# Attention of one layer, with its heads piped one behind the other over the batch entries

## The diff under test

The Fori loop over entries is gone. Each engine now runs an unrolled sequence of slots, one for each head of each entry; in slot s the query-side scores and the row maximum of head s are made, and 20 heads behind it the key-side scores and the exponential of head s - 20. All else is put into the slots by tables: (slot, place) gives a kind of work, its index and the entry it is for, relative to the current one. The query-side scores have banks 0 to 2 and the key-side scores banks 3 to 5 (both triples serve the query side in the first 16 slots, and the key side in the last 16); banks 6 and 7 go round for all other work. The mask of the key side is no longer a matmul: GpSimd sets the masked part of the exponentials to zero by two affine selects for each head. The weighted values are packed by transfers, 16 rows for each head, into two tiles of 128 full partitions; the sums of the softmax go through DRAM to a shape of 128 x 64, are inverted there, go back to DRAM, and are read in spread over 16 partitions each. The output projection sums over two groups in place of four. The stack transfers are cut in four by heads. The first stack lies in x1's place, so each entry's rows of x1 are loaded for the attention into x_b, and all of x1 is loaded again near the end.

```diff
+ATTEND_PE = {
+    (1, 0): [("max_turn", 0, -1)],
+    (2, 0): [("outputs", 2, -2)],
+    (2, 2): [("mix", 0, -3)],
+    (3, 2): [("project", 3, 1)],
+    (4, 2): [("mix", 1, -3)],
+    (6, 0): [("outputs", 3, -2)],
+    (7, 0): [("values", 0, 1)],
+    (7, 2): [("values", 1, 1)],
+    (9, 0): [("turn", 0, 2)],
+    (10, 0): [("outputs", 0, -1)],
+    (10, 2): [("turn", 1, 2)],
+    (11, 2): [("project", 0, 2)],
+    (12, 2): [("outputs", 1, -1)],
+    (14, 0): [("project", 1, 2)],
+    (15, 2): [("project", 2, 2)],
+}
...
+ATTEND_POOL = {
+    (1, 0): [("mid", 1, 1)],
...
+    (2, 1): [("mid", 2, 1)],
...
+    (8, 1): [("v_copy", 0, 0)],
...
+ATTEND_SP = {
+    (4, 0): [("sums", 2, 0)],
+    (5, 0): [("parts", 1, 3), ("stack", 3, 2), ("sums", 3, 0)],
+    (7, 0): [("parts", 2, 3), ("parts", 3, 3), ("by_row", 0, 0), ("shares", 0, 0)],
+    (8, 0): [("rows", 0, 5)],
+    (9, 0): [("spread", 0, 0)],
+    (10, 0): [("stack", 0, 3), ("sums", 0, 1)],
+    (12, 0): [("stack", 1, 3)],
+    (13, 0): [("stack", 2, 3)],
+    (14, 0): [("maxima", 0, 2), ("sums", 1, 1)],
+    (15, 0): [("parts", 0, 4)],
+}
+FIRST_SLOT, LAST_SLOT = -72, 167
...
+    PROBS = 6
+    LAG = HEADS + 4
...
+    SIDE = (6, 7)
...
+        stack0 = x1[0:KROWS].rearrange("p t d -> p (t d)").bitcast(BF16).rearrange("p (w h t) -> p w h t", w=2, h=HEADS)
+        stack = [[stack0[:, 0], stack0[:, 1]], [stack1[:, 0], stack1[:, 1]]]
...
-        block_max = probs[:, PROBS - 1, 0:HEADS * (SCORES // P)].rearrange("p (h c) -> p h c", h=HEADS)
...
+        def query_banks(a):
+
+            return 3 * (a % 2) if a < HEADS else 0
+
+        def key_banks(v):
+
+            return 3 * (v % 2) if v >= UNITS - HEADS else 3
...
+                def stack_up(b, g):
+
+                    sp.wait_ge(parts_out, 64 * (b + 1))
+                    if b >= 2:
+                        sp.wait_ge(by_key, HEADS * (b - 2) + QUAD * (g + 1))
+                    for w, of in enumerate((PARTS_Q, PARTS_K)):
+                        for r, p in enumerate(of):
+                            sp.dma_start(stack[b % 2][w][r * HEAD:(r + 1) * HEAD, g * QUAD:(g + 1) * QUAD, :],
+                                         parts_dram[w, p, b, g * QUAD * HEAD:(g + 1) * QUAD * HEAD]
+                                         .rearrange("(h d) t -> d h t", d=HEAD)).then_inc(stacked[g], 16)
...
+                def pack(b, g):
+
+                    sp.wait_ge(ao_ready, 4 * b + g + 1)
+                    if b >= 2:
+                        sp.wait_ge(side_full, full_at("mix", b - 2, 1))
+                    for j in range(QUAD):
+                        at = (g % 2) * QUAD * HEAD + j * HEAD
+                        sp.dma_start(packed[at:at + HEAD, b % 2, g // 2, :], ao[32 * j:32 * j + HEAD, g, :])\
+                            .then_inc(ao_out[g], 16)
+                    sp.dma_start(sums_dram[b, g * QUAD:(g + 1) * QUAD, :], ao[HEAD::32, g, :]).then_inc(ao_out[g], 16)
+
+                def sums_by_row(b):
+                    for g in range(QUADS):
+                        sp.wait_ge(ao_out[g], AO_DMAS * (b + 1))
+                    sp.dma_start(sums[:], sums_dram[b].rearrange("h (s t) -> (h s) t", s=P // HEADS))\
+                        .then_inc(sums_landed, 16)
+
+                def shares_to_dram(b):
+                    sp.wait_ge(inverted, b + 1)
+                    sp.dma_start(shares_dram[b].rearrange("h (s t) -> (h s) t", s=P // HEADS), sums[:])\
+                        .then_inc(shares_out, 16)
+
+                def shares_spread(b):
+                    sp.wait_ge(shares_out, 16 * (b + 1))
+                    if b:
...
+                for s in range(FIRST_SLOT, LAST_SLOT):
+                    prep(ATTEND_SP.get((s % HEADS, 0), ()), s // HEADS)
...
+                def select(v):
+
+                    pool.wait_ge(exp_done, v + 1)
+                    row = probs[:, v % PROBS, :]
+                    three = bass.AP(row.tensor, row.offset, [list(row.ap[0]), [512, 3], [1, P]])
+                    nc.gpsimd.affine_select(out=three, in_=three, compare_op=ALU.is_ge, fill=0.0, base=0,
+                                            pattern=[[0, 3], [1, P]], channel_multiplier=-1).then_inc(selected, 1)
+                    last = probs[:, v % PROBS, AT[3]:AT[3] + P]
+                    nc.gpsimd.affine_select(out=last, in_=last, compare_op=ALU.is_ge, fill=0.0, base=0,
+                                            pattern=[[1, P]], channel_multiplier=-1).then_inc(selected, 1)
+
...
+                def head_max(a):
+                    b, h = a // HEADS, a % HEADS
+                    dve.wait_ge(by_query, a + 1)
+                    if b >= 2 and h == 0:
+                        dve.wait_ge(neg_ready, SEQ_TILES * (b - 1))
+                    nc.vector.tensor_reduce(block_max[:, b % 2, h, :],
+                                            scores(query_banks(a)).rearrange("p (c n) -> p c n", n=P), AX_X,
+                                            ALU.max).then_inc(maxed, 1)
+
...
+                def invert(b):
+                    dve.wait_ge(sums_landed, 16 * (b + 1))
+                    nc.vector.reciprocal(sums[:], sums[:]).then_inc(inverted, 1)
+
+                def share(b, k):
+                    dve.wait_ge(spread, 16 * KT * (b + 1))
+                    for g in (2 * k, 2 * k + 1):
+                        dve.wait_ge(ao_out[g], AO_DMAS * (b + 1))
+                    to = packed[:, b % 2, k, :]
+                    nc.vector.tensor_tensor(to, to, shares[:, k, :], ALU.mult).then_inc(scaled, 1)
+
...
+                def exponential(v):
+                    act.wait_ge(by_key, v + 1)
+                    if v >= PROBS:
+                        act.wait_ge(side_full, full_at("outputs", *divmod((v - PROBS) // QUAD, QUADS)))
+                    nc.scalar.activation(probs[:, v % PROBS, :], scores(key_banks(v)), ACT.Exp).then_inc(exp_done, 1)
+
+                def weighted(b, g):
+                    act.wait_ge(side_full, full_at("outputs", b, g))
+                    if b:
+                        act.wait_ge(ao_out[g], AO_DMAS * b)
...
+                def take(kind, b, i):
+
+                    n = USE[kind, b, i]
+                    taken.append(n)
+                    assert taken == list(range(n + 1)), (kind, b, i)
+                    if n >= 2:
+                        pe.wait_ge(*read(*IN_ORDER[n - 2]))
+                    return bank(kind, b, i)
 
...
+                def query_scores(a):
+
+                    b, h = a // HEADS, a % HEADS
+                    q, k_ = stack[b % 2]
+                    pe.wait_ge(stacked[h // QUAD], 16 * 12 * (b + 1))
+                    if a >= HEADS:
+                        pe.wait_ge(maxed, a)
+                    elif a >= 2:
+                        pe.wait_ge(maxed, a - 1)
+                    at = 0
+                    for qt in QUERY_TILES:
+                        col, n = at % 512, (qt + 1) * P
+                        to = ps[:, query_banks(a) + at // 512, :]
+                        nc.tensor.matmul(to[:, col:col + n], q[0:KSTACK, h, qt * P:(qt + 1) * P], k_[0:KSTACK, h, 0:n],
+                                         start=True, stop=False)
+                        m = nc.tensor.matmul(to[:, col + n - P:col + n], identb[:], mask_q[:], start=False, stop=True)
+                        at += n
+                    m.then_inc(by_query, 1)
+
+                def key_scores(v):
+
+                    b, h = v // HEADS, v % HEADS
+                    q, k_ = stack[b % 2]
+                    pe.wait_ge(max_stacked, 48 * (b + 1))
+                    if v == 0:
+                        pe.wait_ge(maxed, HEADS)
+                    elif v < UNITS - HEADS:
+                        pe.wait_ge(exp_done, v)
+                    elif v == UNITS - HEADS:
+                        pe.wait_ge(maxed, UNITS)
                     else:
-                        pe.wait_ge(full_ready, 8 * b + 2 * n - 2)
-                    for k in range(KT):
-                        m = nc.tensor.matmul(ps[:, SIDE[n % 2], :], w[:, k, g * P:(g + 1) * P], ynT[:, k, :], start=(k == 0),
-                                             stop=(k == KT - 1))
-                    m.then_inc(proj_done, 1)
...
+                def outputs(b, g):
+                    pe.wait_ge(selected, 2 * (HEADS * b + (g + 1) * QUAD))
+                    pe.wait_ge(v_copied, 4 * b + g + 1)
+                    to = take("outputs", b, g)
+                    for kt in range(SEQ_TILES):
+                        for j in range(QUAD):
+                            h = g * QUAD + j
+                            m = nc.tensor.matmul(to[32 * j:32 * j + 32, kt * P:], v_ones[:, kt, h, :],
+                                                 probs[:, (HEADS * b + h) % PROBS, AT[kt]:AT[kt] + COLS[kt]],
+                                                 start=(kt == 0), stop=(kt == SEQ_TILES - 1))
+                    m.then_inc(side_full, 1)
...
+                def mix(b, half):
```

(195 more changed lines are left out.)

506 lines of the change are left out of this document (276 added, 230 removed).

## The program it belongs to

```python
# x: the output of the delta-rule block, (8, 512, 256)
y = layernorm(x)
xn = rmsnorm(y, w_ln1)
q, k, v = (xn @ W.T reshaped to (b, s, 16 heads, 16)  for W in (Wq, Wk, Wv))
attn = einsum('bqhd,bkhd->bhqk', q, k) / sqrt(16)
attn = softmax(where(causal, attn, -inf))
h = einsum('bhqk,bkhd->bqhd', attn, v).reshape(b, s, 256)
y = y + h @ Wo.T
# then the mixture of experts on rmsnorm(y, w_ln2), and out = x + y + moe
```

## Baseline

| | |
|---|---|
| time, median of 3 runs | 2044.8 us (2041.49 to 2047.85) |
| the profiled execution: its own time / its span | 2045.27 us / 2043.2 us |
| PE, DVE, ACT, POOL busy in the span | 1607.8, 1214.5, 767.1, 507.7 us |
| granted TensorE clock, mean | 0.873 |
| attend's first transfer issued | 741.3 us |
| first row maximum of entry 0 / of the last head of entry 7 | 804.3 / 1354.8 us |
| last matmul of attend starts | 1407.5 us |

### Profiler output for the unedited kernel

The page is one execution under the profiler, slowest core; times in us unless marked ns, Lnnn a source line. Parts: engine busy times, 40 slices in busy tenths (PEclk is TensorE's granted clock), DMA queues, the critical chain, the costliest instruction groups (busy, mean ns, idle before and its releaser), DMA issues. The chain is left out here.

```text
span 2043.2 us, 35632 instructions
## 1 busy us (share of the span) xinstructions
PE 1607.8 (79%) x13018; PEld 1049.7 (51%) x13019; DVE 1214.5 (59%) x1876; ACT 767.1 (38%) x1446; POOL 507.7 (25%) x479
## 2 busy tenths in 40 slices
PE   4669889888989952779779779776669999999920
PEld 2346565565666731455445445444555666666610
DVE  3867986996897645776776666654682222222223
ACT  3436555545645521424424424423302323332300
POOL 2702622622542323110110110002401111111056
PEclk9769889989979976889889889887559999999965
DMA  3010011002000036515615614603411111111135
GB/s 52 1 22 12 11 24 26 12 17 35 15 12 20 26 114 93 91 37 63 94 38 58 94 41 54 94 2 138 151 51 44 46 46 44 44 46 46 36 101 156
DMA packets 95098, 107.57 MB, mean 53 GB/s; under 512 B 8940, under 2 KB 86520, under 8 KB 94968
## 3 DMA queue, kind: packets, MB, share of 16 engines
q1 hardware_dynamic: 82944, 82.61, 19.7%
q0 software_dynamic: 6528, 17.83, 3.2%
q10 hardware_dynamic: 5496, 5.27, 0.9%
HBM read 70.69 MB, written 34.60 MB: 52 GB/s over the span
## 5 line engine op out<-in xcount | busy, mean ns | idle before, releaser
L2144 DVE TENSOR_TENSOR experts_silu<-ps,experts_sig 128x512 f32<-128x512 f32 x72 | 49.8, 692 | 322.2 <-ACT experts_sig L2095 322.2
L1461 DVE TENSOR_REDUCE attend_probs<-ps 128x10 f32<-128x1280 f32 x128 | 182.4, 1484 | 32.8 <-PE ps L1627 32.8
L1491 DVE RECIPROCAL ps<-ps 128x512 f32<-128x512 f32 x32 | 107.7, 3366 | 115.4 <-PE ps L1682 115.4
L1558 ACT ACTIVATE attend_probs<-ps 128x1280 f32<-128x1280 f32 x128 | 151.6, 1235 | 56.1 <-PE ps L1655 54.1
L538 POOL TENSOR_TENSOR delta_o_rms<-delta_o_rms,minus_half 128x16 f32<-128x16 f32 x32 | 97.6, 3051 | 298.5 <-DVE delta_o_rms L1149 242.7
L2012 POOL DMA_INDIRECT experts_x_in<-xn_by_token,row_token x72 | 68.3, 949 | 376.6 <-PE ps L2025 320.2
L1625 PE MATMUL ps<-attend_k_stack,attend_q_stack 96*128 96x512 bf16 (+3 forms) x512 | 113.5, 304 | 59.8 <-DMA attend_k_stack<-parts 35.4
L1653 PE MATMUL ps<-attend_q_stack,attend_k_stack 99*128 99x512 bf16 (+3 forms) x512 | 126.3, 331 | 40.8 <-DMA attend_q_stack<-attend_max_rows 36.0
L1400 POOL CAST attend_part<-attend_full 128x512 bf16<-128x512 f32 x32 | 27.3, 887 | 461.6 <-DVE attend_full L1446 461.6
L2035 PE MATMUL ps<-w_gate,experts_xT 128*128 x288 | 137.4, 600 | 0.7 <-issue 0.7
L2051 PE MATMUL ps<-w_down,experts_hT 128*128 x576 | 136.2, 380 | 0.4 <-issue 0.4
(11 more groups left out here) (254 smaller groups left out, 3448.9 us busy)
## 6 DMA issues: line engine op xcount, KB each, us to landing
parts<-attend_part SPq DMA_DIRECT2D x32, 384.0 KB, 3.3
attend_q_stack<-parts SPq DMA_DIRECT2D x48, 256.0 KB, 8.6
attend_k_stack<-parts SPq DMA_DIRECT2D x48, 256.0 KB, 18.0
y_by_expert<-experts_y SPq DMA_DIRECT2D x72, 128.0 KB, 1.7
delta_x_in<-in_x SPq DMA_DIRECT2D x32, 128.0 KB, 5.4
delta_x_res<-in_x SPq DMA_DIRECT2D x32, 128.0 KB
x_by_token<-delta_x_res SPq DMA_DIRECT2D x32, 128.0 KB
x<-x_by_token SPq DMA_DIRECT2D x8, 512.0 KB, 7.1
```

Of the source, the lines that this page charges most:

```text
L1461: nc.vector.tensor_reduce(block_max[:, h, :], ps[:, bank:bank + 3, :].rearrange("p a n -> p (a n)")[:, 0:SCORES] .rearrange("p (c n) -> p ...
L1491: nc.vector.reciprocal(ps[:, SIDE[1], :], ps[:, SIDE[1], :]).then_inc(recip_done, 1)
L1558: nc.scalar.activation(probs[:, h % PROBS, :], ps[:, bank:bank + 3, :].rearrange("p a n -> p (a n)")[:, 0:SCORES], ACT.Exp).then_inc(exp_d ...
```

## Timing with the edit

The kernel now needs 7.8% less time.

The changed kernel takes 1887.6 us (median of 4 runs, 1884.51 to 1888.74), against 2046.3 us for the kernel before in the same comparison: a ratio of 0.9225, 95% interval 0.9204 to 0.9246. It is 159 us faster; 1925 us with a range of 1885 to 1975 was predicted. The profiled execution has a span of 1887.0 us, and the block of attention is where it differs: from its first transfer to the first activation of the routing block it was 1410.2 - 741.3 us long and is now 1254.8 - 741.3, 155 us less.

The account below looks back on a forecast made before the run. Attention was taken as bound by its order of work, not one engine. Overlapped, 57 us to the first head, 47, 392, 34 and 16 give 546 us against 668, 122 less, or about 1925 us; range 1885 to 1975.

Parts of the forecast that it names:

- attention was bound by its order of work: Attention, 604.7 us: no single engine bounds it; phases wait for maxima, exponentials and the seam; an entry takes 75.2 us.
- TensorE at about 48 us an entry: TensorE's busy time in attention: 60.8 us an entry, less 12.8 for key masks and some 8 for other work, put at 48.
- An entry of 56 us: Steady entries of attention: light and heavy slots mixed over 16 slots give 56 us an entry, 7 x 56 = 392.
- a slot to be 2.7 us at the least: Slots of attention: scores 0.80 us, reduction 1.48 and handoffs make about 2.7; with projection or output group 3.1 to 5.4.
- The first 16 slots: Start of attention, after the way to the first head: the first 16 slots take 47 us.
- The first head: Way into attention: some 57 us to the first head, 63.3 before.
- The end: End of attention: 34 us for 20 trailing heads, 16 for the chain of transfers, share and last projection.
- Transfers as the risk: SP's queue: about 80 transfers, 38 us of issue an entry; late stacks could mean 80 us entries, about 2100; slower 0.03.

## Afterwards

### Why the prediction was right, and where it was too small

**The main cause.** The largest single part of the 159 us, about half, comes from interleaving the two phases of attention, the query-side heads of one entry with the key-side heads of an earlier one, which keeps TensorE busy and its clock up. Putting the phases apart again in the changed kernel, with the same work and the query side still an entry ahead, made it 85.6 us slower (1973.2 us, 64.8 us for an entry in place of 50.6). Of these 85.6 us, 13.3 are waits for pieces of the stack, which this kernel's tables, made for the interleaved order, send for too late. In the changed kernel an entry is 50.6 us long in the steady part and TensorE is busy for 47.4 of 51 at a granted clock of 1.00; before it was 75.2 us, with 60.9 busy of 75 at 0.93.

A comparison from the other side says less. The kernel before with its spreading matmuls, its reciprocals and half of its projection gone and its seam (the way of the maxima between the phases) taken out as well, the phases still in turn, took 1985.7 us. That is 89 us more than the changed kernel with its masks on TensorE (1896.9 us), which does about that work. But 50.6 us of it are waits for the next entry's stack, which the changed kernel sends for an entry ahead, and 13.5 are the longer way to the first head (64.2 and 50.7 us, by the traces). About 25 us are left there for the interleaving and all else.

These two windows, of the kernel before and of the changed one, are each about an entry:

```profile
954.00:1029.00 75.00, 60.86 (x468) 36.96 (x467) 51.94 (x60) 29.59 (x39) 7.27 (x11) 0.93 0.42 64
```

```profile
931.00:982.00 51.00, 47.40 (x388) 28.41 (x384) 38.17 (x56) 29.89 (x36) 21.05 (x47) 1.00 0.47 130
```

TensorE's busy time fell by 13.5 us and its idle time from 14.1 to 3.6 us. With the phases apart again in the changed kernel TensorE was busy for 54.07 us of a 64.82 us entry, for the same matmuls, at a clock of 0.89. So about half of the 13.5 us, at the least, is less work, and the rest came with the higher clock of the interleaved order.

**That attention was bound by its order of work, waiting for maxima, for exponentials and in the seam: right, but for the size of one wait.** TensorE stood idle for 118.2 us in the 604.7 of the kernel before: 63.3 in the seam, 24.4 for the maxima of single heads, 18.6 for the chain of the softmax sums, and only 10.6 for exponentials. All these waits are less than the gain of 159 us, so a part of it is busy time: less work, at a higher clock. Work taken out in the old order gave little: the reciprocals, 108 us of VectorE, gave 14 us; with the spreading matmuls and half of the projection as well, 46 us; with GpSimd's selects in place of the masks, only 28 us, since TensorE then waited 31.2 us for these selects. The seam between the phases, where TensorE waited 7.9 us an entry for the maxima to be split, transposed and stacked, gave 53.5 us when it alone was left out. But seam and work together gave 57 us, not 100: the transfers of the next stack, which had landed under the seam, became the next wait, 50.6 us at the seven turns of entries. No single wait or piece of work that was taken out alone accounts for the gain.

**TensorE at about 48 us an entry: the number right, in part by luck.** It was 47.4. The forecast took 12.8 us an entry off for the masks and 8 for the other work, which leaves 40, and put 48 by judgment, as matmuls overlap. The masks were 3.8 us of TensorE's busy time in an entry (50.82 with them, 46.98 without). The clock had no term in the forecast: at 0.89, with the phases apart, the same work kept TensorE busy for 54.1 us.

**An entry of 56 us: the step that was too large.** The forecast had taken a slot to be 2.7 us at the least and up to 5.4 us where an output group and a projection meet. The first was right: the light slots start 2.62 us apart, 0.8 of scores, 1.49 of reduction and 0.33 for both handoffs. But the heavy ones took 2.9 to 3.7 us in the steady entries, and only 46 times in the whole stage did TensorE wait for a maximum, for 46.6 us. The clock, 1.00 in the steady part where it had been 0.92, had no term here either. From the first maximum of the second entry to the last maximum the seven entries took 353 us (827.3 to 1180.6) and not 392, 39 us less. That is the term behind most of the 37 us between 1925 and 1888; the measured time lies 3 us inside the fast end of the range, 1885.

**The smaller terms.** The first 16 slots took 34.7 us (792.6 to 827.3) and not 47: the query side has both triples of banks there, which was in the code and not in the sum. The first head came after 51.6 us (57 forecast). The end was longer: the last exponential ended at 1222.4 us, 42 us after the last maximum began (34 forecast), and the last sums, shares and projection took until 1254.8, 32 us (16 forecast); before the last projection TensorE waited 17.6 us for the sums and shares on their way through DRAM. The start (18 us less) and the end (24 more) nearly cancel. With the 39 us of the entries the misses add up to 33 us, and the forecast had rounded its sum up by 2.

**Transfers as the risk: it did not come.** The 80 or so transfers an entry took SP some 0.4 to 0.6 us each at the median of their lines, a stack's piece of 64 KB landed 2.2 us after its issue, and what SP waited for in two steady entries were mostly the inverted sums, off the path of the heads:

```profile
SPq L1480 <- DVE attend_sums L1677: 13.5, 2, 7.1
SPq L1488 <- DMA shares<-attend_sums: 1.1, 2, 0.6
```

The masks alone, put back on TensorE, cost 9.3 us in all and 2.6 us an entry where TensorE bounds the slots. In the last entry the kernel with masks was the faster one, 51.0 us against 53.1, at a higher granted clock (0.93 against 0.85). A slot that TensorE bounds grew by 0.25 us with them. By the Trainium skill's page "TensorE: Matmul & The Clock Gate", section "Wait — 56ns, not 53.3ns?", a matmul of 128 columns at full clock follows the last one after 55.6 ns, so four masks are an estimated 0.22 us. The growth of the slot agrees.

What stays open is how the 85.6 us divide between the interleaving as such, the places in the tables that fit it, and the clock: the tables were not laid out anew for the separated phases, and no run holds the clock. Open too is how the other 73 us of the gain divide between the lead of the query side, which hides the seam, the stacks sent an entry ahead, and the work taken out. No run takes these out of the changed kernel one by one, but for the masks.

### What to carry to other kernels

Where two phases bound by different engines follow each other for each entry, run them side by side on different entries, with a lag long enough for the slow way round (here the maxima through VectorE, TensorE, ScalarE and a transfer), and send for the next operands a whole entry ahead in pieces. Don't price such a change by the busy time that it takes out, nor by adding up the waits that it ends: here work alone gave 46 us, the seam alone 53.5, both together 57, as the stacks then came late, and the new order with all of it 159. Count the heads that have a second set of banks, and the end, where the lag and a chain of small transfers stand bare (18 us lost behind the last maximum here), as terms of their own.

### What the runs showed of the hardware that was not expected

The wait in the seam had a second cost: TensorE came out of it at the lower of its two clocks, 1.2 in place of 2.4 GHz. The kernel before, behind the seam:

```profile
1063.10 0.61 PE L1653 MATMUL ps<-attend_q_stack,attend_k_stack 99*128 99x512 bf16 x1 [5.09 <-DMA attend_q_stack<-attend_max_rows]
...
1064.57 0.63 PE L1653 MATMUL ps<-attend_q_stack,attend_k_stack 99*128 99x512 bf16 x1
```

```profile
1043.00:1058.00 15.00, 9.87 (x68) 5.48 (x66) 13.92 (x19) 2.17 (x4) 0.00 (x0) 0.92 0.00 0
1058.00:1073.00 15.00, 9.39 (x65) 5.43 (x68) 9.21 (x23) 7.82 (x7) 7.23 (x11) 0.63 0.42 129
```

The heads start 1064.57 - 1063.10 = 1.47 us apart there and 0.80 us at full clock (853.20 to 854.00 us), and the granted clock of that stretch is 0.63. In all eight entries the first matmul behind the seam took 0.61 us, where one like it takes 0.38 or 0.39 at full clock. Leaving the seam out still gained less than its waits, 53.5 us of 63.3, as other waits came out behind it. The Trainium skill's page "TensorE: Matmul & The Clock Gate", section "HAM oscillation — how this bites in real kernels", describes a loop whose wait for a transfer makes TensorE start each following piece at the low clock. This trace agrees, at every entry.

Less work went with a lower clock where the waits stayed. Reducing the work in the old order brought the granted clock from 0.92 to 0.90 (804 to 1300 us), and to 0.84 with the masks moved to GpSimd's selects, for which TensorE then waited as well. The changed kernel's last entries were granted 0.78 and 0.91 where the same kernel with the masks on TensorE had 1.00 in about the same stretch. These are one trace of each kernel, and that the missing work is what lowered the clock is not shown apart from the waits.
